# Scores two tiles ahead, first norms in the building phase, and a clamp fused into a subtraction, in four wide attentions

## The edit

- In `tokens` the scores of even tiles go to banks 0 and 1 and of odd tiles to banks 2 and 5, and the scores of tile i+1 are issued ahead of the output of tile i-1. The tile of tokens is turned two tiles ahead, into either half of bank 7.
- The first two tiles are normed and turned in the building phase; their statistics are taken before the last additions of the phase ahead (`first_tiles`).
- In the last tiles, where no scores are left, TensorE's list has products of the next attention (`heads_kv`) or of the MLP (`up`) between the turned probabilities and the outputs.
- The clamp at zero and the subtraction become one instruction, max(maximum, 0) - score, and the exponential gets the negative scale. The clamped maximum itself (`mx2`) is computed once for both halves, after both.

The semaphore that is declared anew and the second list of GpSimd calls (as the first, for attentions 2 and 3) are left out.

```diff
...
@@ -321,13 +322,14 @@
 
         def up_slot(l, b, f):
 
-            if l == 2 and b == 0:
-                bank, half = ((2, 4, 5, 6)[f // 2], f % 2)
+            if b == 0 and l > 0:
+                bank, half = (((2, 4, 5, 6) if l == 2 else (0, 1, 2, 5))[f // 2], f % 2)
             else:
                 bank, half = f // 2, f % 2
             return ps[:, bank, half * 256:(half + 1) * 256]
 
-        TURN_M = ((7, 7), (5, 5), (4, 2), (5, 5))
+        TURN_M = ((7, 7), (7, 7), (4, 2), (7, 7))
+        SCORES = ((0, 1), (2, 5))
 
         def turn_bank(l, b):
 
@@ -543,8 +545,8 @@
             def tokens(a):
                 for n in range(TILES):
                     k = n % 2
-                    if n + 2 < TILES:
-                        power(f"T{a}", n + 2, 1)
+                    if n + 3 < TILES:
+                        power(f"T{a}", n + 3, 1)
                     if n == 0:
                         pool.wait_ge(crow_ready, a + 1)
                     pool.wait_ge(z_ready, SEQ[a] * TILES + n + 1)
@@ -585,12 +587,14 @@
 
             pool.wait_ge(xb_ready, TILES)
             mlp_rows(0, "L0_mlp_b2")
+            first_norms(0)
             keys(0, range(2))
-            first_norms(0)
+            power("T0", 2, 1)
             keys(0, range(2, H))
             tokens(0)
+            first_norms(1)
             keys(1, range(2))
-            first_norms(1)
+            power("T1", 2, 1)
             keys(1, range(2, H))
             tokens(1)
             mlp_rows(1, "L1_b_fc2")
...
@@ -845,14 +851,15 @@
                               start=(d == 0), stop=(d == 1))
                 last.then_inc(kv_ps, 1)
 
-            def turn_z(tile, n, bank=7):
-
-                k = tile % 2
+            def turn_z(tile, n):
+
+                k, at = tile % 2, 256 if tile == 1 else 0
                 pe.wait_ge(z_ready, n + 1)
-                if n >= 1:
+                if n >= 1 and tile != 1:
                     pe.wait_ge(h_ready, n)
                 for d in range(DH):
-                    last = nc.tensor.transpose(ps[:, bank, d * P:(d + 1) * P], z[:, k, 0, d * P:(d + 1) * P], ident[:, :])
+                    last = nc.tensor.transpose(ps[:, 7, at + d * P:at + (d + 1) * P],
+                                               z[:, k, 0, d * P:(d + 1) * P], ident[:, :])
                 last.then_inc(zT_ps, 1)
 
             def keys(a, seq):
@@ -888,7 +895,8 @@
                         heads_kv(a, h + 1)
                     products(h)
                     if h == 0:
-                        turn_z(0, seq * TILES, bank=6)
+                        turn_z(0, seq * TILES)
+                        turn_z(1, seq * TILES + 1)
 
             def tokens(a, seq):
 
@@ -898,21 +906,23 @@
                 def constant_row():
 
                     pe.wait_ge(vacc_ready, H * (a + 1))
-                    pe.wait_ge(vw_act, H * (a + 1))
-                    pe.wait_ge(vw_dve, H * (a + 1))
                     mm(ps[:, 6, 0:D], ones[:, :], vacc[:, :], start=True, stop=False)
                     mm(ps[:, 6, 0:D], ones[0:1, :], bo[:, a, :], start=False, stop=True).then_inc(crow_ps, 1)
 
                 def scores(g):
                     n, k, b = base + g, g % 2, g // 2
                     pe.wait_ge(h_ready, n + 1)
-                    if g >= 1:
-                        pe.wait_ge(s_used, n)
+                    if g == 1:
+
+                        pe.wait_ge(vw_act, H * (a + 1))
+                        pe.wait_ge(vw_dve, H * (a + 1))
+                    elif g >= 2:
+                        pe.wait_ge(s_used, n - 1)
                     sl = slice(2 * (b % 2), 2 * (b % 2) + 2)
                     for half in range(2):
                         cols_of = slice(4 * half, 4 * half + 4)
                         for d in range(DH):
-                            last = mm(ps[:, half, :], hT[:, k, d, 0:P],
+                            last = mm(ps[:, SCORES[k][half], :], hT[:, k, d, 0:P],
                                       A[:, d, b // 2, cols_of, sl, :].rearrange("p r s k -> p r (s k)"),
                                       start=(d == 0), stop=(d == 1))
                         last.then_inc(s_half if half == 0 else s_ps, 1)
@@ -939,33 +949,36 @@
                         last = mm(ps[:, 6, 0:D], pT[:, k, c, :], VW[:, b, c, :], start=(c == 0), stop=(c == PAIRS - 1))
                     last.then_inc(o_ps, 1)
 
-                for i in range(TILES):
-                    scores(i)
-                    if i == 0:
-                        constant_row()
+                scores(0)
+                constant_row()
+                turn_z(2, base + 2)
+                scores(1)
+                for i in range(1, TILES + 1):
+                    if i < TILES or a % 2 == 1:
+                        turn_p(i - 1)
+                    if i + 2 < TILES:
+                        turn_z(i + 2, base + i + 2)
+                    if i + 1 < TILES:
+                        if a % 2 == 1 and i == TILES - 2:
+                            pe.wait_ge(h_ready, base + TILES)
+                            turn_m(a, 0)
+                        scores(i + 1)
+                    elif a % 2 == 1:
+                        if i == TILES - 1:
+                            turn_m(a, 1)
+                            pe.wait_ge(s_used, base + TILES - 1)
+                            up(a, 0, range(0, 4))
+                        else:
+                            pe.wait_ge(s_used, base + TILES)
+                            up(a, 0, range(4, FT))
                     else:
-                        turn_p(i - 1)
-                    if i + 1 < TILES:
-                        turn_z(i + 1, base + i + 1)
-                    if a % 2 == 1 and i == TILES - 2:
-                        turn_m(a, 0)
-                    if i >= 2:
-                        output(i - 2)
-                if a % 2 == 1:
-                    pe.wait_ge(s_used, base + TILES)
-                    up(a, 0, range(0, 4))
-                    turn_m(a, 1)
-                output(TILES - 2)
-                if a % 2 == 0:
-                    pe.wait_ge(s_used, base + TILES)
-                    heads_kv(a + 1, 0)
-                    heads_kv(a + 1, 1)
-                else:
-                    up(a, 0, range(4, 6))
-                turn_p(TILES - 1)
-                output(TILES - 1)
-                if a % 2 == 1:
-                    up(a, 0, range(6, FT))
+                        if i == TILES - 1:
+                            pe.wait_ge(s_used, base + TILES - 1)
+                            heads_kv(a + 1, 0)
+                        else:
+                            turn_p(TILES - 1)
+                            heads_kv(a + 1, 1)
+                    output(i - 1)
 
             def attend2(seq):
                 base = seq * TILES
@@ -1239,10 +1252,11 @@
                 if i >= 11 and i % 8 == 3:
                     values0(i // 8 - 1)
 
-            def plus_one(n, bank=7):
-
-                act.wait_ge(zT_ps, n + 1)
-                a_(hT[:, n % 2, :, 0:P], ps[:, bank, 0:D].rearrange("p (d n) -> p d n", d=DH), ACT.Identity,
+            def plus_one(n):
+
+                at = 256 if n % TILES == 1 else 0
+                act.wait_ge(zT_ps, n + (2 if n % TILES == 0 else 1))
+                a_(hT[:, n % 2, :, 0:P], ps[:, 7, at:at + D].rearrange("p (d n) -> p d n", d=DH), ACT.Identity,
                    bias=ones[:, 0:1]).then_inc(h_ready, 1)
 
             def scaled(n, scale, offset, bank=7):
@@ -1291,7 +1305,8 @@
                         a_(VW[C:P, 1 - h % 2:B:2, h // 2, :], ps[C:P, 4 + k, :].rearrange("p (g n) -> p g n", g=2),
                            ACT.Copy).then_inc(vw_act, 1)
                     if step == 1:
-                        plus_one(seq * TILES, bank=6)
+                        plus_one(seq * TILES)
+                        plus_one(seq * TILES + 1)
 
             def tokens(a, seq):
                 base = seq * TILES
@@ -1308,23 +1323,23 @@
                 for g in range(TILES):
                     n, k = base + g, g % 2
                     act.wait_ge(sub_half, 8 * a + g + 1)
-                    a_(prob[:, k, 0:HALF], prob[:, k, 0:HALF], ACT.Exp, scale=scale).then_inc(e_half, 1)
+                    a_(prob[:, k, 0:HALF], prob[:, k, 0:HALF], ACT.Exp, scale=-scale).then_inc(e_half, 1)
+                    act.wait_ge(s_used, n + 1)
+                    a_(prob[:, k, HALF:H * C], prob[:, k, HALF:H * C], ACT.Exp, scale=-scale)
+                    act.wait_ge(mx2_ready, 8 * a + g + 1)
+                    a_(prob[:, k, H * C:PN], mx2[:, k, :], ACT.Exp, scale=-scale).then_inc(e_ready, 1)
                     if g >= 1:
                         turned_p(g - 1)
-                    act.wait_ge(s_used, n + 1)
-                    a_(prob[:, k, H * C:PN], mx2[:, k, :], ACT.Exp, scale=-scale)
-                    a_(prob[:, k, HALF:H * C], prob[:, k, HALF:H * C], ACT.Exp, scale=scale).then_inc(e_ready, 1)
-                    if g + 1 < TILES:
```

(46 more changed lines are left out.)

## What the kernel has to compute

```python
def _cross_attention(q_in, kv_in, wq, bq, wk, bk, wv, bv, wo, bo, bias_k, bias_v):
    b, q_len, _ = q_in.shape
    t = kv_in.shape[1]
    qh = (q_in @ wq + bq).reshape(b, q_len, H, K)
    kh = (kv_in @ wk + bk).reshape(b, t, H, K)
    vh = (kv_in @ wv + bv).reshape(b, t, H, K)
    kh = jnp.concatenate([kh, jnp.broadcast_to(bias_k, (b, 1, H, K))], axis=1)
    vh = jnp.concatenate([vh, jnp.broadcast_to(bias_v, (b, 1, H, K))], axis=1)
    scale = jnp.sqrt(jnp.asarray(K, q_in.dtype))
    logits = jnp.einsum('bqhk,bthk->bhqt', qh, kh) / scale
    weights = jax.nn.softmax(logits, axis=-1)
    ctx = jnp.einsum('bhqt,bthk->bqhk', weights, vh).reshape(b, q_len, H * K)
    return ctx @ wo + bo

def _forward(x, xf_1, xf_2, ...):        # blocks L1 and L3
    x = x + _cross_attention(_layer_norm(x, ln1_scale, ln1_offset), xf_1, ...)
    x = x + _cross_attention(_layer_norm(x, ln2_scale, ln2_offset), xf_2, ...)
    h = _layer_norm(x, ln_mlp_scale, ln_mlp_offset)
    return x + jax.nn.gelu(h @ w_fc1 + b_fc1, approximate=False) @ w_fc2 + b_fc2

x = _L0_xattn_ref(ctx_2048, x, mask_BxS2_ik0, ...)
x = _L1_xattn_ref(x, ctx_2048, ctx_2048, ...)
x = _L2_xattn_ref(x, ctx_2048, mask_BxS2_bf1, ...)
x = _L3_xattn_ref(x, ctx_2048, ctx_2048, ...)
```

## The kernel as it stood

| | us |
|---|---|
| median of 3 runs | 987.83 |
| lowest and highest | 987.25, 994.11 |
| the profiled execution's own time | 988.65 |
| its span | 986.9 |

### Profiler output for the unedited kernel

How to read it: one execution, slowest core, us unless ns; L and a number is a source line. 1 busy time by engine, 2 the same in 40 slices (tenths; PEclk the granted TensorE clock), 3 DMA queues, 4 the chain that set the end, 5 groups by cost and what they waited for, 6 DMA issues and landing times.

```text
span 986.9 us, 15781 instructions
## 1 busy us (share of the span) xinstructions
PE 897.6 (91%) x5624; PEld 747.5 (76%) x5624; DVE 618.5 (63%) x1376; ACT 488.5 (49%) x1204; POOL 490.4 (50%) x509
## 2 busy tenths in 40 slices
PE   3899987899989999988899898899999989989798
PEld 2688866898956679656798787898966779756698
DVE  4678886416778857788332556325779857798440
ACT  1566655654753347533562444754653337532562
POOL 4757875473533335454386062383543335465373
PEclk8899999999999999999999999999999999999999
DMA  8623313002450014300000100202550014100001
GB/s 280 202 72 93 90 37 97 1 2 86 151 202 1 1 55 159 108 0 1 1 23 21 65 1 1 96 2 64 160 215 1 0 43 150 65 1 1 1 12 33
DMA packets 26594, 64.02 MB, mean 65 GB/s; under 512 B 2963, under 2 KB 15763, under 8 KB 25364
## 3 DMA queue, kind: packets, MB, share of 16 engines
q1 hardware_dynamic: 26516, 63.01, 19.6%
HBM read 57.22 MB, written 5.77 MB: 64 GB/s over the span
## 4 chain that ended last, share of the span: by engine, by line
PE 74%; DVE 14%; ACT 4%; issue 4%; POOL 2%; DMA 1%; SPq 1%; DVEq 0%; ACTq 0%; POOLq 0%
PE ps L915 8%; PE ps L939 8%; PE ps L842 6%; PE ps L844 6%; PE ps L882 5%; PE ps L871 4%; PE ps L756 4%; PE ps L741 3%; PE ps L686 3%; PE ps L687 3%; PE ps L688 3%; PE ps L667 3%; PE ps L668 3%; PE ps L669 3%; PE ps L730 2%
## 5 line engine op out<-in xcount | busy, mean ns | idle before, releaser
L915 PE MATMUL ps<-arena,hT 128*128 128x512 f32 x256 | 121.6, 619 | 19.5 <-ACT hT L1245 19.5
L939 PE MATMUL ps<-arena,pT_all 128*128 128x256 f32 x512 | 116.4, 380 | 7.3 <-ACT pT_all L1304 5.9
L555 POOL TENSOR_TENSOR prob<-prob,rinv 128x512 f32<-128x512 f32 x32 | 49.5, 1547 | 135.0 <-DVE rinv L1633 135.0
L939 PEld LDWEIGHTS ps<-arena,pT_all 128*128 128x128 f32 x512 | 94.8, 190 | 20.5 <-ACT pT_all L1304 6.8
L522 POOL TENSOR_TENSOR rstd<-var,neg_half 128x1 f32<-128x1 f32 (+1 forms) x56 | 35.5, 634 | 149.9 <-DVE var L1456 149.9
L530 POOL TENSOR_TENSOR arena<-arena,rinv 128x640 f32<-128x640 f32 x64 | 80.4, 1256 | 53.5 <-DVE rinv L1441 53.1
L915 PEld LDWEIGHTS ps<-arena,hT 128*128 128x128 f32 x256 | 49.2, 197 | 73.3 <-issue 49.0
L1311 ACT ACTIVATE prob<-prob 128x512 f32<-128x512 f32 x32 | 20.2, 631 | 162.9 <-DVE prob L1621 162.9
L1166 ACT ACTIVATE arena<-ps,nb 128x320 f32<-128x320 f32 x128 | 66.3, 523 | 67.3 <-DVE nb L1426 66.8
L1209 ACT ACTIVATE arena_r<-ps,cols 128x256 fp32r<-128x256 f32 x128 | 66.3, 518 | 61.4 <-PE ps L669 61.3
L574 POOL TENSOR_TENSOR arena_r<-arena,arena_r 128x512 fp32r<-128x512 f32 x64 | 83.8, 1329 | 13.2 <-ACT arena L1210 13.2
(11 more groups left out here) (159 smaller groups left out, 2352.9 us busy)
## 6 DMA issues: line engine op xcount, KB each, us to landing
ring<-in_heads_dram SPq DMA_DIRECT2D x64, 512.5 KB, 3.5
w<-in_w_dram SPq DMA_DIRECT2D x8, 1024.0 KB, 6.3
first_r<-spare_k SPq DMA_DIRECT2D x24, 160.0 KB
first_q<-spare_q SPq DMA_DIRECT2D x48, 64.0 KB, 2.8
spare_k<-HL SPq DMA_DIRECT2D x8, 320.0 KB, 2.6
spare_q<-HL SPq DMA_DIRECT2D x8, 256.0 KB, 2.2
x<-in_x_dram SPq DMA_DIRECT2D x1, 1024.0 KB, 9.8
lnb<-in_lnb_dram SPq DMA_DIRECT2D x4, 256.0 KB, 6.8
```

The costliest lines, as they stand in the source:

```text
L915: last = mm(ps[:, half, :], hT[:, k, d, 0:P], A[:, d, b // 2, cols_of, sl, :].rearrange("p r s k -> p r (s k)"), start=(d == 0), stop=(d = ...
L939: last = mm(ps[:, 6, 0:D], pT[:, k, c, :], VW[:, b, c, :], start=(c == 0), stop=(c == PAIRS - 1))
```

## On the chip

The edit saved 2.9% of the run time.

The changed kernel takes 961.35 us (median of 4 runs, 960.5 to 962.28), the kernel before 987.94 us in the runs beside it. The ratio is 0.9707 with a 95% interval of 0.9678 to 0.9736: faster by 2.9%, some 29 us by the ratio, 26.6 us between the medians and 27.2 us between the profiled spans. 955 us was predicted, with a range of 947 to 969.

What follows compares the result with a forecast made beforehand. TensorE was taken to bound the middle of each attention, with gains at both ends: 29.2 us of waits plus 6.8 of slow stretches, less about 3, leaves 33 us, 987.8 to 955 us; range 947 to 969, 8 times in 10.

Steps and rivals of the forecast that it cites:

- TensorE alone holds the middle of an attention: Middle of a wide attention: TensorE busy all of 32.00 us, VectorE 27.91; reordering gives nothing there.
- Nearly all of 29.2 us of waits: Both ends of each attention: TensorE's waits of 19.5, 5.9 and 3.8 us, nearly all expected to go.
- Four slow stretches of 1.7 us: Once in each attention, eight score products after a long pause take 5.40 us, not 3.70; 6.8 us expected back.
- About 3 us against it: Loss at the last tile's scores: first MLP batch turned ahead, GpSimd taking its norm after two weight-splitting pieces.
- The fused subtraction takes work off VectorE: VectorE's softmax: fused takes about as long as the plain 0.69 us and saves a small clamp; no TensorE work saved.
- Slower if the fused instruction took three times as long: VectorE passes TensorE's 8.0 us a tile, losing some 64 us, ending near 1019; slower by over 1%: chance 0.02.

## Looking back

### Why the prediction was right in direction and size, and where its steps failed

The main cause of the gain is that TensorE no longer stands still at the heads and tails of the four attentions. In the profiled executions its idle time fell by 23.1 us, from 89.3 to 66.2, and its busy time by 4.1 us. The wait of the scores for their turned tile, 19.5 us before, is zero. The reordering alone (the changed kernel with the clamp at zero apart from the subtraction again) is worth 17 us, with a ratio of 0.9828 to the kernel before; the fusion of the two adds 10 to 12 us to it, and 0.9707 is the ratio of both.

- **TensorE alone holds the middle of an attention, so nothing is won there.** Right: 21.00 us of 21.00 busy between 425 and 446 us after the change. But the margin had no price in the prediction. One tile takes TensorE 7.98 us there. VectorE's round, its work for one tile, is 7.15 us with the fusion; without it, it is 7.86 us in the second and fourth attention and 8.10 us in the first and third, where it then holds TensorE.
- **Nearly all of 29.2 us of waits would go.** 22.0 us went: the scores' wait for their turned tile went from 19.5 us to 0, the outputs' for the turned probabilities from 5.9 to 2.1, but the MLP's first products' for the last softmax grew from 3.8 to 5.1. The outputs wait 2.3 us more than before for the addition to x, and 1.5 us for scaled probabilities are new ahead of the turning. Against that two waits went that the prediction did not count: those for a normed tile ahead of its turning, 3.4 us in the attentions (now 0) and 4.7 us for the MLPs (now 2.1).
- **Four slow stretches of 1.7 us, after long pauses of TensorE.** The kernel before had three (5.30, 5.40 and 5.40 us for eight score products), and the length of the pause did not decide: two of them came after a pause of 1.56 us, and in the fourth attention the products took 3.70 us after one of 3.00 us. And the start of the MLP kept a stretch at a mean granted clock of 0.67 after the second attention (463 to 468 us, 0.66 in its place before) and got one after the fourth: 0.72 (896 to 902 us), 1.00 before (924 to 930 us). The term was 6.8 us, and TensorE's busy time fell by 4.1.
- **About 3 us against it, for turning the first MLP batch ahead of the last scores, with its norm behind weight splitting on GpSimd.** This is the term that was mis-sized, and it is not new with the change: the kernel before had the same turning ahead of its last scores, and in GpSimd's list the same power (the reciprocal root of the variances, which VectorE's norm needs) behind the splitting, and VectorE waited 2.59 us for it. After the change VectorE stood 3.23 and 3.24 us behind that power, and passed it on to TensorE as 1.25 and 2.57 us in each pair of attentions. With the power moved ahead alone the kernel took 953.27 us, ratio 0.9626: what the old place still cost was 8 us and not 3, since it stops the last softmax too, which stands behind the norm in VectorE's list. This term alone accounts for most of the 6 us between 955 and 961.
- **The fused subtraction takes work off VectorE, not off TensorE, and is worth a small clamp.** The duration was right (0.687 us on average, 0.691 for the plain one). The step failed all the same: with the clamp apart the changed kernel took 973.17 us, 12 us more (10 us at an equal granted clock). The change puts the norm z of a tile just where GpSimd scales probabilities, and z takes 1.13 us there for two tiles of each attention and 0.80 us for three, and not 0.41. With the clamp too, which GpSimd's addition stretched to 0.71 us, VectorE's round in the first attention was 8.1 us and not 7.15. At the head of an attention TensorE's own pace is faster than that, so it waits: it stood idle for 3.2 us and not 1.2 in the first attention, for 2.73 and not 1.18 at the head of the second, and late in the second it waited 3.45 us for one addition and not 1.25.
- **Slower if the fused instruction took three times as long.** It did not.

That the time fell into the range is in part luck. Without the fusion, which got no term in the sum, the same reordering took 973.17 us (970.66 us in its fastest execution), outside the 947 to 969 us; so a gain that was not counted made up for terms that came short.

Heads and tails both carried a share. With the products of the next attention or MLP back in their old places in the tails the kernel took 969.77 us (ratio 0.9797), 9 us more; with each output behind the next tile's turned probabilities 968.8 us (0.9779), 7 us more, with 2.39 us of waiting for tile 1's probabilities in each attention.

What stays open: the effects of the parts are differences of ratios whose intervals reach 0.2 to 0.6% to either side, so 5 and 7 us are known to some 4 us, and the 9 us of the tails to some 6 us. The fusion was worth 12 us with the new order and 6.7 us in the kernel before; this interaction of 5 us (3 to 4 at an equal granted clock) is no more than the error of the totals. It rests on the stage times: with z moved behind the statistics, out of the way of the scaling, the first attention and the building of the second took 120.32 us and not 122.40. In the second attention that move gave nothing (90.37 and 90.40 us), as the clamp then met the weight splitting.

### What to carry to other kernels

When one engine's idle time is taken away by order, compute the next engine's round first, and set it beside the pace of the first engine where that is fastest. Here VectorE's round was 7.15 us with the fusion and 7.86 to 8.1 us without; beside TensorE's 7.98 us in the middle that looks like a close call, but at the heads TensorE's groups of scores come 5 us apart, and the longer round cost 10 to 12 us in all. A clamp that takes 0.17 us alone can take several times that where another engine's work gets in its way, so its removal can be worth more than its own time. And a small operation that others wait for (a power of 0.71 us) belongs ahead of the bulk work in its engine's list, not behind it; that move was worth another 8 us.

### What the runs showed of the hardware

VectorE's TENSOR_SCALAR instructions in SBUF were stretched by GpSimd's bulk work, up to about the end of GpSimd's instruction: z (128 x 256) took 0.41 us alone and 1.13 us beside GpSimd's scaling, and the clamp of 128 x 8 numbers 0.17 us alone, 0.71 us beside an addition and 1.21 us beside a weight split of 1.27 us. The Trainium skill, page "VectorE: DVE Perf Modes", section "Mode 2×_2P — use both read ports for one tensor", says that an instruction with one SBUF tensor in and out can read its tensor through both read ports, and the page "GPSIMD Engine Reference", section "8. Key points", that GpSimd shares its SBUF interfaces with VectorE and contends with such instructions or with those that have two SBUF inputs. The trace agrees for both kinds. For the second it depends on which engine began: the product of probabilities and reciprocals, both in SBUF, took 0.691 to 0.693 us in every one of 32 cases, and in all of them it began 0.05 us ahead of GpSimd's scaling (286.80 and 286.85 us). Where GpSimd began first, a subtraction with two inputs in SBUF, 0.68 us alone (at 462.79 us), took 1.77 us. After the change, on GpSimd and VectorE:

```profile
924.09 4.28 POOL L576 TENSOR_TENSOR arena_r<-arena,arena_r 128x512 fp32r<-128x512 f32 x3
```

```profile
924.20 1.77 DVE L1500 TENSOR_TENSOR hL<-hT,hH 128x512 fp32r<-128x512 f32 x1
```

The fused instruction, which reads the scores from PSUM, took 0.686 to 0.689 us in all 64 cases.

BATCH_NORM_STATS2, which has one input too, took 0.42 us beside GpSimd's scaling, as elsewhere.

The granted clock moves times far from the edit: the untouched stage between the second and the third attention lasted from 224.03 us (mean granted clock 0.99) to 229.68 us (0.96) in these kernels. Executions of one kernel differ by as much (970.66 us at a mean clock of 0.985 and 976.26 us at 0.981), so no edit is shown as the cause.
